# Who issues the first sequence's Q stack transfers: ScalarE in place of SyncE

## The chip, the cores and the metric

The kernel runs on the 8 cores of one Trainium2 chip. Each core works on its own 8 of the 64 sequences; no core waits for another. The metric is the device time of one execution in microseconds (us), that of the slowest core. Each core has five engines with an instruction queue of its own, worked off in order: TensorE (PE, matmuls), VectorE (DVE), ScalarE (ACT), GpSimd (POOL) and SyncE (SP), which only issues transfers. Transfers are carried out by 16 DMA engines that all the queues share.

## The reference, cut to what matters

One post-norm decoder layer on x of shape (64, 256, 256): self-attention with 16 heads of 16, a cross-attention to a context of 77 tokens, and a feed-forward with ternary weights, each followed by a residual sum and a layer norm, all in float32.

```python
q = split(x @ Wq.T + bq);  k = split(x @ Wk.T + bk);  v = split(x @ Wv.T + bv)
attn = softmax(where(causal, einsum('bhsd,bhtd->bhst', q, k) * scale, -inf))
x = layernorm(x + (attn @ v) @ Wp.T + bp)
x = layernorm(x + softmax(x @ ctx.T masked) @ ctx)
x = layernorm(x + x @ ternary(Wf).T)
```

## The kernel before, in words

Every engine runs a list of steps that is written out by hand as one string in `ORDER` (lines 56 to 121): a word is a step, `*4` repeats it, and the n-th appearance of a word is its n-th piece of work. Waits on semaphores sit inside the steps; an engine never leaves its list's order, so whatever stands behind a waiting instruction waits too.

A core's eight sequences n = 0 to 7 go through the layer in a software pipeline. For a sequence, the 256 features are two halves c = 0, 1 of eight heads each. The head of the pipeline is this:

- `xT_hi` (ACT, line 491) and `xT_lo` (DVE for n = 0, POOL from n = 1, line 271) split the transposed input into two parts of fewer bits.
- `qk` (PE, line 761) computes Q and K of one half in 12 matmuls, six for each (a row of line 761 with x12 is one such step); `v` computes V in 12. All write the one PSUM bank `ps_head`, so `qk` of the next sequence waits until ACT's `v_copy` (line 515) has emptied it, and it needs that sequence's `xT_lo`.
- Q and K are then cut into three bf16 parts: hi by ACT (`qk_hi`, line 501), middle by ACT (`qk_mid`, line 508) out of DVE's `rest` (line 634), low by DVE for n = 0 and POOL after that (line 285).
- The scores are one deep matmul of stacked parts: 16 rows of a head are laid six times over each other in `q_stack` as hi, hi, hi, middle, middle, low, and in `k_stack` in another order, so that one matmul sums six products of parts. Further rows hold the causal mask, and two rows the negated row maxima. The stacks are filled from `parts` by DMA, since the rows change partitions: six transfers for Q and six for K, each issued by `put` (line 279).
- `max` (PE, line 849; DVE's `maxr`, line 648) computes the scores once for their row maxima; `negmax`, `mT`, `mT_copy` (ACT, line 525) and SyncE's `mrow` (line 361) bring these into the Q stack; `st` (line 878), `exp`, `sel` and `av` are the second pass, softmax and the product with V.

For n = 0 the transfers are issued half by half: 64 KB each, the Q ones all on SyncE (`first_stack`), the K ones of hi and middle on GpSimd (`stack_k`), K's low one on SyncE. From n = 1 both halves go together, 128 KB each and all twelve on SyncE (`stack`), as soon as the second half of that part is there. There are three stack buffers. The tile `parts` is single: `qk_hi` of half c of sequence n waits in `need_stack` (line 222) until all stack transfers of the sequence before have landed, and so does the first `max` of a half. SyncE also issues, between these, the input loads (`load_x`, `load_xT`), the mask rows of the three buffers (`load_masks`, line 328) and the stores.

A transfer's issue takes its queue's time: SyncE starts its next one only when the last is handed over.

Of the kernel before, what the change touches and what calls it, by code (L numbers as in the profile page):

```python
# [47 lines left out]
QUERY_EXP = [MASK_HIGH - KEY_EXP[0]] + [MASK_LOW - e for e in KEY_EXP[:-1]]  # L48


PARTS = {"qk": 2, "qk_hi": 2, "rest": 2, "qk_mid": 2, "low": 2, "first_stack": 2, "stack_k": 2,
         "max": 12, "maxr": 12, "negmax": 2, "mT": 2,
         "mT_copy": 2, "mrow": 2, "st": 12, "exp": 12, "sel": 12, "av": 4, "y": 2, "div": 2, "ynT": 2, "ynT_hi": 2,
         "ynT_lo": 2}
# [15 lines left out]
    "scalar":  # L70
        "xT_hi w_hi*4 qk_hi qk_mid qk_hi qk_mid xT_hi v_copy qk_hi mT_copy xT_hi qk_mid qk_hi qk_mid v_copy exp*6 "
        "mT_copy qk_hi*2 qk_mid exp*4 qk_mid exp xT_hi exp xT_hi mT_copy v_copy qk_hi mT_copy exp*3 ynT_hi*2 qk_hi "
        "exp*5 qk_mid*2 exp*4 mT_copy xT_hi v_copy norm0 ynT_hi qk_hi exp mT_copy exp h1T_copy exp ynT_hi qk_hi exp "
        "qk_mid exp softmax exp*2 qk_mid exp p2T exp*4 mT_copy v_copy xT_hi ynT_hi norm0 qk_hi exp*3 mT_copy qk_mid "
# [34 lines left out]
def order(engine):  # L109
    found, times = [], {}  # L110
    for word in ORDER[engine].split():
        name, _, repeat = word.partition("*")
        for _ in range(int(repeat or 1)):
            i = times.get(name, 0)
            times[name] = i + 1
            found.append((name, *divmod(i, PARTS.get(name, 1))))
    return found


def decoder_layer(nc, x, xT, ctx_in, ctxT_in, weights, vectors, bp, out):  # L120
# [12 lines left out]
    with ExitStack() as ctx:  # L133
        def sb(name, shape, dt=F32):
            return ctx.enter_context(nc.sbuf_tensor(name, shape, dt))
# [4 lines left out]
        def sem(name):  # L140
            return ctx.enter_context(nc.semaphore(name))
# [32 lines left out]
        xT_hi = sb("xT_hi", [P, 2, EC, S], F32R)  # L174
        xT_lo = sb("xT_lo", [P, 2, EC, S], F32R)
        parts = sb("parts", [P, NPARTS, 2, EC, S], BF16)
        rest = sb("rest", [P, EC, 2, S])
# [38 lines left out]
        q_in, k_in = ([[sem(f"{n}_in{b}{c}") for c in range(EC)] for b in range(SBUF)] for n in "qk")  # L216
# [32 lines left out]
        def need_xT_lo(eng, n):  # L249
            if n == 0:  # L250
                eng.wait_ge(first_xT_lo_ok, 1)
            elif n > 0:
                if n > 0:
                    eng.wait_ge(xT_lo_ok, n)


        def need_low(eng, n, c):
            if n == 0:
                eng.wait_ge(first_low_ok, c + 1)
            elif n > 0:  # L260
                if 2 * (n - 1) + c + 1 > 0:
                    eng.wait_ge(low_ok, 2 * (n - 1) + c + 1)
# [12 lines left out]
        def put(eng, n, c, i, part, landed):  # L275
            chunks = slice(c, c + 1) if n == 0 else slice(0, EC)
            for at, of in enumerate((Q_PARTS, K_PARTS)[i]):
                if of == part:
                    eng.dma_start(stack[n % SBUF][i][DH * at:DH * at + DH, :, chunks, :], parts[:, part, i, chunks, :])\  # L279
                        .then_inc(landed, D)  # L280
# [10 lines left out]
        def run(engine, steps):  # L291
            for name, n, k in order(engine):
                steps[name](n, k)

        @block.sync
        def _(sp):

            def load_weights(i):
                sp.dma_start(w_raw[:, i], weights[:, i]).then_inc(w_in[i], D)

            def load_xT(n, k):
                need_xT_lo(sp, n - 2)
                sp.dma_start(xT_raw[:, n % 2], xT[n]).then_inc(xT_in[n % 2], D)
                if n == 0:
                    load_weights(0)
                    load_weights(1)
                    sp.dma_start(vecs[:, :, :], vectors[:, :, :]).then_inc(vecs_in, D)
                    load_weights(2)  # L310


            def load_x(n, k):
                if n + 1 - XBUF > 0:
                    sp.wait_ge(z_ok[0], n + 1 - XBUF)
                sp.dma_start(xt[:, n % XBUF], x[n].rearrange("(t p) e -> p t e", p=P)).then_inc(x_in[n % XBUF], D)


            def load_rest(n, k):
                load_weights(4)  # L320
                load_weights(3)
                sp.dma_start(bp_row[:, :], bp[:, :]).then_inc(bp_in, D)


            def load_masks(b, k):
                sp.wait_ge(cst, CONSTANTS)
                for i, first in enumerate((KROWS + 2, KROWS)):
                    sp.dma_start(stack[b][i][first:P].rearrange("p r c s -> p (r c) s"),
                                 mask_wide[i][first:P].rearrange("p k q -> p (k q)")
                                 .unsqueeze(1).to_broadcast([P - first, EC * R, S])).then_inc(mask_in[b], D)  # L330


            def load_ctx(n, k):
                if n - 1 > 0:
                    sp.wait_ge(mm_xav, n - 1)
                sp.dma_start(ctx_sb[:, n % 2], ctx_in[n]).then_inc(ctx_landed[n % 2], D)
                sp.dma_start(ctxT[:, n % 2], ctxT_in[n]).then_inc(ctx_landed[n % 2], D)


            def stack_parts(n, c):  # L340
                b = n % SBUF
                if UNITS * (n - SBUF + 1) > 0:
                    sp.wait_ge(mm_st, UNITS * (n - SBUF + 1))
                if n or c == 0:
                    if n == 0:
                        sp.wait_ge(cst, CONSTANTS)
                    sp.dma_start(stack[b][0][KROWS:KROWS + 2, :, :, :], zero_rows[:, :]).then_inc(q_in[b][c], D)
                for part, ready in enumerate((qk_hi_ok, mid_ok, None)):
                    if part == 2:
                        need_low(sp, n, c)  # L350
                    else:
                        sp.wait_ge(ready, 2 * n + c + 1)
                    put(sp, n, c, 0, part, q_in[b][c])
                    if n or part == 2:
                        put(sp, n, c, 1, part, k_in[b][c])


            def mrow(n, c):
                sp.wait_ge(mT_ok, 2 * n + c + 1)
                for t in range(T):  # L360
                    sp.dma_start(stack[n % SBUF][0][KROWS:KROWS + 2, :, c, t * P:(t + 1) * P],
                                 negmax_t[2 * R * t:2 * R * (t + 1), :]).then_inc(mrow_in[c], D)


            def store(n, k):
                sp.wait_ge(norm_ok[2], n + 1)
                sp.dma_start(out[n].rearrange("(t p) e -> p t e", p=P), o_sb[:, n % 2]).then_inc(out_done[n % 2], D)

            run("sync", dict(load_xT=load_xT, load_x=load_x, load_ctx=load_ctx, load_rest=load_rest, load_masks=load_masks,
                             first_stack=lambda n, k: stack_parts(0, k), stack=lambda n, k: stack_parts(n + 1, 1), mrow=mrow, store=store))  # L370
            for i in range(2):
                sp.wait_ge(out_done[i], D * (B // 2))
# [104 lines left out]
        def _(act):  # L477
# [30 lines left out]
                act.activation(parts[:, 1, :, c, :], rest[:, c], ACT.Copy).then_inc(mid_ok, 1)  # L508


            def v_copy(n, k):
                act.wait_ge(mm_v, n + 1)
                if 4 * (n - 1) > 0:
                    act.wait_ge(mm_av, 4 * (n - 1))
                act.activation(v_ext[:, n % 2, :, :, 0:DH].rearrange("p t h d -> p (t h) d"),
                               ps_head[:, :].rearrange("p (m d) -> p m d", d=DH), ACT.Copy).then_inc(v_ok, 1)
# [26 lines left out]
            def normalize(ln):  # L543
                def step(n, k):
                    z = ln_tiles[ln][:, n % 2]
                    act.wait_ge(shift_ok[ln], n + 1)
                    for t in range(T):
                        last = act.activation(z[:, t, :], z[:, t, :], ACT.Identity, bias=shift[:, n % 2, ln, t:t + 1],  # L548
                                              scale=rstd[:, n % 2, ln, t:t + 1])
                    last.then_inc(norm_ok[ln], 1)  # L550
                return step
# [21 lines left out]
            def h2T_high(n, k):  # L573
                act.wait_ge(mm_h2T, n + 1)
                act.activation(h2T_hi[:, n % 2].rearrange("p c s -> p (c s)"), ps_tail[n % 2][:, :], ACT.Copy)\
                    .then_inc(h2T_hi_ok, 1)

            run("scalar", dict(w_hi=w_high, xT_hi=x_high, qk_hi=qk_high, qk_mid=qk_middle, v_copy=v_copy, mT_copy=mT_copy,
                               exp=exp, ynT_hi=ynT_high, norm0=normalize(0), norm1=normalize(1),
                               h1T_copy=h1T_copy, softmax=softmax, p2T=p2T_copy, h2T_hi=h2T_high))  # L580

# [450 lines left out]
```

## Time and profile before

| | us |
|---|---|
| three timed runs | 249.15, 250.45, 250.9 (median 250.45) |
| profiled execution, its own time from the first to the last instruction: the span of its slowest core (core 2) | 248.4 |
| spans of the other cores in it | 246.6 to 248.0 |
| PE, DVE, POOL, ACT busy on core 2 | 193.8, 165.7, 142.0, 126.8 |
| chain that ended last, by engine | PE 32%, DMA 25%, SyncE's queue 19%, ACT 7%, DVE 7% |

The span runs from the first to the last instruction of the slowest core in one profiled execution. The timed runs include what lies around that: they stand 0.75 to 2.5 us above the span, the median 2.05 us. Times in the rows below count from the span's start. A row of the timeline that ends in x6 has merged six neighbouring instructions; the bracket at its end tells how long the engine sat idle before it and what ended that. "SPq" is SyncE's queue: a DMA row there is the issuing, not the moving of the data.

### The profile page before, as it was taken

Reading aid. Unit: us, or ns where it says so; the run is one execution under the profiler, and the core shown is the slowest. Engines: PE = TensorE matmul, PEld = TensorE weight load, DVE = VectorE, ACT = ScalarE, POOL = GpSimd, SP = SyncE. Lnnn points to the kernel's source line nnn. Section 1 sums busy time; section 2 is a strip of 40 time slices with the busy share of each in tenths; the row PEclk is TensorE's granted clock in tenths of the full one; section 3 lists DMA queues with packets and bytes.
Section 4 is the critical chain, followed back from the end, with each engine's and each line's share of the span. In section 5 each row is a group of like instructions: output and inputs, shape, how many; then the busy total and the mean of one; then the engine's idle time right before and its main releaser. Section 6 shows DMA issues by size and latency. Waiting matters only on the chain.

```text
span 248.4 us, 5278 instructions; the slowest of 8 cores (246.6 to 248.4 us)
## 1 busy us (share of the span) xinstructions
PE 193.8 (78%) x1836; PEld 150.7 (61%) x1840; DVE 165.7 (67%) x423; ACT 126.8 (51%) x285; POOL 142.0 (57%) x277
## 2 busy tenths in 40 slices
PE   7478668387659939997997997799769989779580
PEld 2266455265457738875975885678557767466270
DVE  4432754149446824886796998289749999887844
ACT  4332235138047625756785873187427788555410
POOL 7446093208917834664884698339527969841402
PEclk9756997979979985999999999589979999999857
DMA  6785869969926990896399299119941102110012
GB/s 151 216 161 110 154 190 117 130 114 121 123 30 137 116 106 7 104 119 76 70 128 193 54 126 122 17 46 131 118 97 53 44 4 67 30 42 1 26 61 84
DMA packets 26473, 23.58 MB, mean 95 GB/s; under 512 B 3238, under 2 KB 24623, under 8 KB 26447
## 3 DMA queue, kind: packets, MB, share of 16 engines
q1 hardware_dynamic: 26127, 22.59, 59.3%
q0 software_dynamic: 320, 0.66, 1.1%
q8 instruction: 15, 0.25, 0.5%
q14 instruction: 11, 0.09, 0.2%
HBM read 6.77 MB, written 2.10 MB: 36 GB/s over the span
## 4 chain that ended last, share of the span: by engine, by line
PE 32%; DMA 25%; SPq 19%; ACT 7%; DVE 7%; issue 6%; POOL 3%; DVEq 0%; POOLq 0%; ACTq 0%
SPq L279 16%; DMA q_stack<-parts 13%; DMA k_stack<-parts 6%; PE ps_head L761 6%; PE ps_st L878 5%; PE ps_max L849 5%; PE ps_av L903 3%; PE ps_tail L943 2%; PE ps_tail L980 2%; PE ps_tail L768 2%; DMA q_stack<-negmax_t 2%; DMA w_raw<-in_weights 2%; PE ps_tail L761 2%; POOL rstd L465 2%; ACT h L548 2%
## 5 line engine op out<-in xcount | busy, mean ns | idle before, releaser
L648 DVE TENSOR_REDUCE rowmax<-ps_max 128x2 f32<-128x512 f32 (+1 forms) x96 | 61.7, 678 | 42.7 <-PE ps_max L849 42.5
L411 POOL TENSOR_SCALAR_AFFINE_SELECT probs<-probs 128x256 f32<-128x256 f32 (+1 forms) x96 | 46.5, 498 | 45.9 <-ACT probs L533 44.9
L533 ACT ACTIVATE probs<-ps_st 128x512 f32<-128x512 f32 x96 | 54.1, 594 | 23.3 <-PE ps_st L878 23.2
L849 PE MATMUL ps_max<-k_stack,q_stack 128*128 128x128 bf16 (+1 forms) x384 | 36.6, 233 | 26.9 <-DMA q_stack<-parts 12.9
L849 PEld LDWEIGHTS ps_max<-k_stack,q_stack 128*128 128x128 bf16 (+1 forms) x384 | 26.4, 104 | 34.2 <-DMA q_stack<-parts 14.2
L878 PE MATMUL ps_st<-q_stack,k_stack 98*128 98x256 bf16 (+1 forms) x256 | 35.7, 264 | 2.8 <-DMA q_stack<-negmax_t 1.7
L465 POOL TENSOR_TENSOR rstd<-vareps,neg_half 128x2 f32<-128x2 f32 x24 | 17.2, 718 | 24.4 <-DVE negmean L717 24.4
L501 ACT ACTIVATE parts<-ps_head,vecs 128x256 bf16<-128x256 f32 x32 | 13.4, 468 | 32.9 <-DMA k_stack<-parts 20.2
L761 PE MATMUL ps_head<-xT_hi,wT_hi 128*128 128x256 f32 x64 | 21.8, 340 | 7.5 <-DVE rest L634 2.8
L903 PE MATMUL ps_av<-probs,v_ext 128*32 128x128 f32 (+1 forms) x512 | 26.6, 337 | 0.0
L878 PEld LDWEIGHTS ps_st<-q_stack,k_stack 98*128 98x128 bf16 x256 | 19.8, 105 | 9.6 <-ACT probs L533 3.4
L634 DVE SCALAR_TENSOR_TENSOR rest<-ps_head,vecs,parts 128x256 f32<-128x256 f32 x32 | 13.9, 477 | 16.2 <-ACT parts L501 16.2
L548 ACT ACTIVATE h<-h,shift,rstd 128x256 f32<-128x256 f32 x32 | 17.4, 592 | 6.7 <-POOL shift L468 6.6
L761 PEld LDWEIGHTS ps_head<-xT_hi,wT_hi 128*128 128x128 f32 x64 | 14.3, 223 | 10.7 <-issue 10.6
L761 PE MATMUL ps_head<-xT_lo,wT_hi 128*128 128x256 f32 x64 | 20.1, 313 | 0.0
L761 PE MATMUL ps_head<-xT_hi,wT_lo 128*128 128x256 f32 x64 | 19.9, 310 | 0.0
L903 PEld LDWEIGHTS ps_av<-probs,v_ext 128*32 128x32 f32 x512 | 14.0, 111 | 9.4 <-issue 1.9
L285 POOL TENSOR_TENSOR parts<-rest,parts 128x512 bf16<-128x512 f32 x14 | 16.1, 1162 | 0.4 <-ACT parts L508 0.3
L761 PEld LDWEIGHTS ps_head<-xT_lo,wT_hi 128*128 128x128 f32 x64 | 14.3, 224 | 0.0
L761 PEld LDWEIGHTS ps_head<-xT_hi,wT_lo 128*128 128x128 f32 x64 | 14.2, 222 | 0.0
L658 DVE STREAM_TRANSPOSE y_raw<-ps_av 128x512 f32<-128x512 f32 x16 | 11.4, 711 | 4.3 <-PE ps_av L903 4.1
L768 PE MATMUL ps_tail<-ident,h 128*128 128x128 f32 x64 | 10.7, 297 | 3.9 <-ACT h L548 3.5
(103 smaller groups left out, 416.9 us busy)
## 6 DMA issues: line engine op xcount, KB each, us to landing
q_stack<-parts SPq DMA_DIRECT2D x42, 128.0 KB
k_stack<-parts SPq DMA_DIRECT2D x42, 128.0 KB, 6.6
xT_raw<-in_xT SPq DMA_DIRECT2D x8, 256.0 KB, 4.8
xt<-in_x SPq DMA_DIRECT2D x8, 256.0 KB, 5.5
out<-o_sb SPq DMA_DIRECT2D x8, 256.0 KB, 2.2
w_raw<-in_weights SPq DMA_DIRECT2D x5, 256.0 KB, 4.8
k_stack<-mask_wide SPq DMA_DIRECT2D x3, 256.0 KB, 7.1
q_stack<-parts SPq DMA_DIRECT2D x12, 64.0 KB
```

What stands on the lines that cost most here:

```text
L279: eng.dma_start(stack[n % SBUF][i][DH * at:DH * at + DH, :, chunks, :], parts[:, part, i, chunks, :])\
L285: eng.tensor_tensor(out=parts[:, 2, :, c, :], in0=rest[:, c], in1=parts[:, 1, :, c, :], op=ALU.subtract)\
L411: pool.affine_select(out=part, in_=part, compare_op=ALU.is_ge, fill=0.0, base=0, pattern=[[0, heads], [1, P]], channel_multiplier=-1).then ...
L465: pool.tensor_tensor(out=rstd[:, b, ln], in0=vareps[:, b, ln], in1=neg_half[:, :], op=ALU.pow).then_inc(rstd_ok[ln], 1)
L533: act.activation(probs[:, g % 2, k % 6, :], ps_st[k % 2][:, :], ACT.Exp, scale=SCALE).then_inc(exp_ok, 1)
L548: last = act.activation(z[:, t, :], z[:, t, :], ACT.Identity, bias=shift[:, n % 2, ln, t:t + 1], scale=rstd[:, n % 2, ln, t:t + 1])
L648: dve.tensor_reduce(dst, ps_max[k % 2][:, :].rearrange("p (j c) -> p j c", c=cols), axis=AX.X, op=ALU.max, negate=True).then_inc(max_ok, 1)
L761: last = pe.matmul(dst, a, m, start=(at == 0), stop=(at == len(passes) - 1))
L768: last = pe.transpose(ps_tail[n % 2][:, (c * T + t) * P:(c * T + t + 1) * P], src[:, n % 2, t, c * P:(c + 1) * P], ident[:, :])
L849: last = pe.matmul(ps_max[k % 2][:, P * j:P * j + P], qs[0:depth, r, c, queries], ks[0:depth, r, c, keys], start=True, stop=True)
L878: last = pe.matmul(ps_st[k % 2][:, at:at + queries.stop - queries.start], ks[0:KROWS + 2, 4 * qq + j, c, keys], qs[0:KROWS + 2, 4 * qq + j ...
L903: last = pe.matmul(ps_av[HW * j:HW * j + HW, qq * S + kb * P:qq * S + S], v_ext[:, n % 2, kb, R * c + 4 * qq + j, :], pr, start=(kb == 0), ...
```

## The change: what it does

The ten Q transfers of hi and middle of the first sequence (three hi and two middle for each half) leave SyncE's `first_stack` and become two `stack_q` steps on ScalarE, both placed behind the second `qk_mid` and ahead of the second `xT_hi`. What is moved where to and on which semaphore its landing is counted stays the same.

```diff
     "scalar":
-        "xT_hi w_hi*4 qk_hi qk_mid qk_hi qk_mid xT_hi v_copy qk_hi mT_copy ...
+        "xT_hi w_hi*4 qk_hi qk_mid qk_hi qk_mid stack_q stack_q xT_hi v_copy qk_hi mT_copy ...
...
             def stack_parts(n, c):
...
-                    put(sp, n, c, 0, part, q_in[b][c])
+                    if n or part == 2:
+                        put(sp, n, c, 0, part, q_in[b][c])
                     if n or part == 2:
                         put(sp, n, c, 1, part, k_in[b][c])
...
+            def stack_q(n, c):
+                for part, ready in enumerate((qk_hi_ok, mid_ok)):
+                    act.wait_ge(ready, c + 1)
+                    put(act, 0, c, 0, part, q_in[0][c])
```

On ScalarE, at the end of the first sequence's Q and K parts, the order before was this (line 508 is `qk_mid`, 491 `xT_hi`, 515 `v_copy`, 501 `qk_hi`, 525 `mT_copy`):

```order
6 L501 ACTIVATE parts<-ps_head,vecs 128x256 x2
7 L508 ACTIVATE parts<-rest 128x2x256
8 L491 ACTIVATE xT_hi<-xT_raw 128x512
9 L515 ACTIVATE v_ext<-ps_head 128x32x16
10 L501 ACTIVATE parts<-ps_head,vecs 128x256 x2
11 L525 ACTIVATE negmax_t<-ps_av 32x128
```

Now, with the line numbers of the changed kernel:

```order
6 L502 ACTIVATE parts<-ps_head,vecs 128x256 x2
7 L509 ACTIVATE parts<-rest 128x2x256
8 L279 DMA q_stack<-parts 16x8x256 x10
9 L492 ACTIVATE xT_hi<-xT_raw 128x512
10 L522 ACTIVATE v_ext<-ps_head 128x32x16
11 L502 ACTIVATE parts<-ps_head,vecs 128x256 x2
```

Ten issues now stand ahead of the second sequence's `xT_hi` and the first sequence's `v_copy`.

On SyncE, from the first sequence's stack to the start of the second one's, the order before was this (line 328 is `load_masks`, 316 `load_x`, 305 `load_xT`, 361 `mrow`, 347 the zeros ahead of a stack):

```order
10 L347 DMA q_stack<-zero_rows 2x8x512
11 L279 DMA q_stack<-parts 16x8x256 x6
12 L279 DMA k_stack<-parts 16x8x256
13 L328 DMA q_stack<-mask_wide 30x16x256
14 L328 DMA k_stack<-mask_wide 32x16x256
15 L316 DMA xt<-in_x 128x2x256
16 L279 DMA q_stack<-parts 16x8x256 x6
17 L279 DMA k_stack<-parts 16x8x256
18 L316 DMA xt<-in_x 128x2x256 x2
19 L305 DMA xT_raw<-in_xT 128x512
20 L361 DMA q_stack<-negmax_t 2x8x128 x2
```

Now:

```order
11 L279 DMA q_stack<-parts 16x8x256
12 L279 DMA k_stack<-parts 16x8x256
13 L328 DMA q_stack<-mask_wide 30x16x256
14 L328 DMA k_stack<-mask_wide 32x16x256
15 L316 DMA xt<-in_x 128x2x256
16 L279 DMA q_stack<-parts 16x8x256
17 L279 DMA k_stack<-parts 16x8x256
```

Each of the two groups of six has shrunk to the low part alone; the rest of SyncE's list, and the lists of the other three engines, are as they were.

## Rows read from the trace of the kernel before

**Rows 1.** Cores: span and granted TensorE clock of the slowest and the fastest.

```profile
core 2: 248.4 us, clock 0.897
core 7: 246.6 us, clock 0.918
```

**Rows 2.** Chain of waits, core 2, first 70 us: start us, us, what.

```profile
13.79 2.92 PE ps_head L761 x12
...
19.11 0.55 SPq L279
...
40.89 0.60 SPq L279
...
41.53 8.19 DMA k_stack<-parts
...
52.12 2.39 PE ps_head L761 x12
```

**Rows 3.** Timeline of SyncE's queue: start us, us, issues.

```profile
12.76 6.90 SPq L279 DMA_DIRECT2D q_stack<-parts  x6
19.70 0.60 SPq L279 DMA_DIRECT2D k_stack<-parts  x1
...
23.62 5.21 SPq L279 DMA_DIRECT2D q_stack<-parts  x6
28.87 1.71 SPq L279 DMA_DIRECT2D k_stack<-parts  x1
...
32.27 1.42 SPq L361 DMA_DIRECT2D q_stack<-negmax_t  x2
33.73 0.61 SPq L347 DMA_DIRECT2D q_stack<-zero_rows  x1
34.39 1.90 SPq L279 DMA_DIRECT2D q_stack<-parts  x3
...
42.78 0.35 SPq L337 DMA_DIRECT2D ctxT<-in_ctxT  x1
```

**Rows 4.** Q issues of each half, then the second sequence's twelve: ns min/median/max, first and last start.

```profile
L279 SPq DMA_DIRECT2D q_stack<-parts x5: 597/603/907, 12.8 to 15.7; - x5
...
L279 SPq DMA_DIRECT2D q_stack<-parts x6: 597/608/1962, 23.6 to 28.2; - x6
...
L279 SPq DMA_DIRECT2D k_stack<-parts x6: 598/610/615, 36.3 to 41.5; - x6
```

**Rows 5.** Timeline of ScalarE, core 2.

```profile
18.52 0.63 ACT L508 ACTIVATE parts<-rest 128x512 bf16<-128x512 f32 x1 [0.94 <-DVE rest L634]
19.05 0.61 ACT L491 ACTIVATE xT_hi<-xT_raw 128x512 fp32r<-128x512 f32 x1
23.11 0.60 ACT L515 ACTIVATE v_ext<-ps_head 128x512 f32<-128x512 f32 x1 [3.45 <-PE ps_head L761]
...
30.39 0.27 ACT L525 ACTIVATE negmax_t<-ps_av 32x128 bf16<-32x128 bf16 x1 [3.99 <-PE ps_av L861]
...
32.50 0.84 ACT L501 ACTIVATE parts<-ps_head,vecs 128x256 bf16<-128x256 f32 x2 [0.80 <-DMA k_stack<-parts]
```

**Rows 6.** Timeline of GpSimd, core 2.

```profile
19.75 1.27 POOL L271 TENSOR_TENSOR xT_lo<-xT_raw,xT_hi 128x512 fp32r<-128x512 f32 x1 [3.88 <-ACT xT_hi L491]
20.96 2.60 POOL L279 DMA_DIRECT2D k_stack<-parts  x5
```

**Rows 7.** Timeline of TensorE: first and last of the second sequence's first `qk`, and two later rows.

```profile
23.86 0.36 PE L761 MATMUL ps_head<-xT_hi,wT_hi 128*128 128x256 f32 x1 [0.78 <-ACT v_ext L515]
...
25.24 0.28 PE L761 MATMUL ps_head<-xT_hi,wT_lo 128*128 128x256 f32 x1
...
31.79 0.28 PE L761 MATMUL ps_head<-xT_hi,wT_lo 128*128 128x256 f32 x1
...
49.97 0.71 PE L849 MATMUL ps_max<-k_stack,q_stack 128*128 128x128 bf16 x8 [4.51 <-DMA k_stack<-parts]
```

**Rows 8.** Stretches of core 2: us, PE busy (x), granted clock, DMA share, GB/s.

```profile
45.50:49.90 4.40, 0.00 (x0) 1.00 1.15 143
50.40:53.70 3.30, 3.30 (x27) 0.50 1.01 140
```

**Rows 9.** The same view, all engines (PE, PEld, DVE, ACT, POOL), while stack 1 fills.

```profile
42.20:49.70 7.50, 3.04 (x35) 2.38 (x35) 1.96 (x3) 1.52 (x4) 2.88 (x5) 1.00 1.16 130
```

**Rows 10.** Timeline of ScalarE on core 0: the same step as the last of group 5.

```profile
32.21 0.84 ACT L501 ACTIVATE parts<-ps_head,vecs 128x256 bf16<-128x256 f32 x2 [3.45 <-DMA k_stack<-parts]
```

More of the change, by code:

```diff
@@ L48 @@
 QUERY_EXP = [MASK_HIGH - KEY_EXP[0]] + [MASK_LOW - e for e in KEY_EXP[:-1]]
-PARTS = {"qk": 2, "qk_hi": 2, "rest": 2, "qk_mid": 2, "low": 2, "first_stack": 2, "stack_k": 2,
+PARTS = {"qk": 2, "qk_hi": 2, "rest": 2, "qk_mid": 2, "low": 2, "first_stack": 2, "stack_k": 2, "stack_q": 2,
          "max": 12, "maxr": 12, "negmax": 2, "mT": 2,
@@ L70 @@
     "scalar":
-        "xT_hi w_hi*4 qk_hi qk_mid qk_hi qk_mid xT_hi v_copy qk_hi mT_copy xT_hi qk_mid qk_hi qk_mid v_copy exp*6 "
+        "xT_hi w_hi*4 qk_hi qk_mid qk_hi qk_mid stack_q stack_q xT_hi v_copy qk_hi mT_copy xT_hi qk_mid qk_hi qk_mid v_copy exp*6 "
         "mT_copy qk_hi*2 qk_mid exp*4 qk_mid exp xT_hi exp xT_hi mT_copy v_copy qk_hi mT_copy exp*3 ynT_hi*2 qk_hi "
@@ L576, in h2T_high @@
                     .then_inc(h2T_hi_ok, 1)
-            run("scalar", dict(w_hi=w_high, xT_hi=x_high, qk_hi=qk_high, qk_mid=qk_middle, v_copy=v_copy, mT_copy=mT_copy,
+            run("scalar", dict(stack_q=stack_q, w_hi=w_high, xT_hi=x_high, qk_hi=qk_high, qk_mid=qk_middle, v_copy=v_copy, mT_copy=mT_copy,
                                exp=exp, ynT_hi=ynT_high, norm0=normalize(0), norm1=normalize(1),
```

## The prediction, made before the changed kernel was run

> **What bounds the kernel now.** I began with the spans of the cores: all eight lie within 1.8 us, the slowest at 248.4 us [rows 1], so one core tells the story. Then the chain of waits of its first 70 us [rows 2]. From 19.11 to 42.14 us the chain lies in SyncE's queue without a break (the issues of line 279 from the first of these rows to 40.89, and the last one at 41.53); then 8.19 us until that transfer has landed; then TensorE starts on the second sequence at 49.97, after 4.51 us of idling for just this landing [rows 7]. From there to the end the order of work is fixed, so I take a shift of this landing as a shift of the end, one for one.
>
> The timeline of SyncE's queue [rows 3] shows where its time goes: about 0.64 us from one stack issue to the next (the twelve of stack 1 run from 34.39 to 42.14 us, 7.75 us). The issue itself takes 0.60 us at the median and up to 1.96 us [rows 4]. So the queue looks like the bound. But two further things stand beside it. First, the twelve transfers of stack 1 move 1.5 MB at a DMA share of 1.16 and 130 GB/s [rows 9]: from the first issue (34.39) to the last landing (41.53 + 8.19 = 49.72) go 15.3 us, twice the 7.75 us of issuing, so there the DMA engines set the time and what counts is when the first hi part is issued. Second, that first issue waits for ScalarE's `qk_hi` of the second sequence's second half, which ends at 32.50 + 0.84 = 33.34 [rows 5]; SyncE, with `mrow` and the zeros ahead, gets there at 34.39 [rows 3]. The queue is thus only 1.05 us late.
>
> **What the change takes off SyncE.** The first half's five Q issues (12.76 to 16.25) cost nothing today: SyncE then waits for the low part until 19.11 [rows 2, 3]. The second half's five are 23.62 to 28.83 less the low one, about 4.6 us [rows 3]. K's low part then leaves 4.6 us earlier. `qk_hi` starts at 32.50, having waited 0.80 us for that landing; TensorE is done at 31.79 + 0.28 = 32.07 [rows 5, 7], so 0.4 us can be had there, and the 1.05 us of lateness besides: **1.4 us at most** on this core, as long as TensorE is where it is now.
>
> **What it puts on ScalarE.** The ten issues stand behind the second `qk_mid`, which starts at 18.52, and ahead of the second sequence's `xT_hi` at 19.05 [rows 5]. No row shows what an issue costs on ScalarE. The nearest are SyncE's rows for the same ten transfers: 0.64 us each in a row without a stall, and 0.81 us as they stood, with the stalls (3.49 + 4.6 us over ten). The cheapest issue in these rows is 0.35 us, of another, smaller transfer (`ctxT`) [rows 3]. Nothing in the trace excludes a still lower price. I take 0.645, since it is the same transfer issued in the same way; ends 0.35 and 0.81. Ten take 6.5 us, and the queue behind them moves as follows on core 2.
> - `xT_hi` starts at 18.55 + 6.5 = 25.05 in place of 19.05, ends at 25.66.
> - `v_copy` follows and is done by 26.3 (was 23.71). Not the last to be ready.
> - GpSimd's `xT_lo` needs `xT_hi`: 0.09 us later it runs its 1.27 us [rows 6] and ends at 27.0.
> - TensorE's `qk` of the second sequence needs both: it starts at 27.05 in place of 23.86 [rows 7], **3.2 us later**.
> - TensorE has then idled since 23.1, some 4 us. Before, it idled from 45.5 to 49.9 us, and in the stretch after that the granted clock was 0.50, the 1.2 GHz level [rows 8]. The same step of 12 matmuls took 2.92 us at that level [rows 2] and 25.24 + 0.28 - 23.86 = 1.66 us at the full one [rows 7]. I add the difference once: **1.26 us**.
> - From there to the end of the second `qk` nothing waits for anything else (row maxima, `mT`, `rest`), so it ends at 32.07 + 4.45 = 36.5. Its `qk_hi` no longer waits for K's landing: 36.54 to 37.38, in place of 33.34.
> - SyncE: `mT_copy` ends at 30.66 + 4.45 = 35.1 [rows 5]; `mrow` and the zeros take 2.1 us [rows 3], so it is free at 37.2 and hi leaves at 37.4 in place of 34.39: **3.0 us later**.
>
> **What is hidden.** GpSimd's five K transfers of the second half stand behind `xT_lo`, so they go from 20.96 [rows 6] to 27.0, the last issued at 29.1. With landings like the 3.5 and 8.2 us of other stack transfers (28.87 to 32.34, and 41.53 to 49.72) they are there by 32.6 to 37.3; `max` needs them at 36.5. That covers all but the slow end, worth 0.8 us. The first half's Q, issued from 18.55 to 21.8, must be there for the first `max` at 28.6; by the same landings it is there at 25.3 to 30.0. TensorE's work up to the landing slips by 4.45 us and stays within the 4.51 + 3.0 us that it idles ahead of it [rows 7].
>
> **The sum.** 15.3 us after the first hi issue the last part has landed, at 52.7 in place of 49.7. Against the profiled execution: 248.4 + 3.0 = 251.4 us of span. The median of the timed runs stands 2.05 us above that span, so 250.45 + 3.0 = **253.5 us**. At 0.645 us without the lower clock it is +1.75 (252.2); at 0.81 us an issue with the lower clock +4.7 (255.2). A price of 0.35 us belongs to the first rival.
>
> The Trainium skill (Perfetto Trace Analysis, Optimization Strategies of Optimizing DMA Performance) says that where the issuing sequencer is solid with descriptor generation, spreading transfers over the engines that can issue may help; by that rule the 1.4 us would be had, and more on other cores. The rows agree on the solid queue from 19.11 to 42.14 us; that the place chosen on ScalarE is ahead of work that TensorE waits for is what makes my sum come out the other way.
>
> **Rivals.**
> 1. *ScalarE's issues are cheap, and it is not slower.* `qk` keeps its start if ScalarE's ten issues end by 21.9 (27.05 - 23.86 = 3.2 us less), that is at 0.33 us each or below; break-even lies at 0.47 us if the clock stays full and 0.34 us if it falls. Then the 1.4 us come in: 250.45 - 1.4 = 249.0. For it: some issues take 0.35 us, and core 0 idles 3.45 us for the K landing [rows 10], so other cores would gain more. Against it: all stack issues took 0.60 [rows 4]. 13%.
> 2. *SyncE and ScalarE issue in turn, not side by side.* From 19.11 SyncE has nine issues of its own to make (two low parts of each half, masks, three `xt`), 0.6 to 1.7 us each [rows 2, 3]. If each of ScalarE's waits for one of these, its ten end some 5 to 8 us later and everything behind too: about 260. For it: issues of 1.56 to 1.96 us while the queue is loaded [rows 4]; against it: none of the twelve of stack 1 is over 0.62. 12%. The Trainium skill (Perfetto Trace Analysis, DMA Instruction — HWDGE) has such a mechanism: the generator of descriptors is shared and locked while one sequencer uses it. No row here can show it, since only SyncE uses that path before.
> 3. *The landing absorbs it.* The data path may be the real limit from 19 to 50 us, the same bytes being moved either way, so that a later first issue meets emptier engines and the last landing hardly moves: 250.5. Against it: 15.3 us from first issue to last landing is 11 steps of 1.08 us plus one unloaded landing, with nothing left to catch up. 15%.
>
> **Chances and range.** The forecast with its bounds (252.2 to 255.2) has 60%. The likeliest gives 253.5. The range, 249.9 to 258.0, leaves out the greater part of rival 1 and rival 2. A measurement of this kernel tells about 1%, 2.5 us, from no change. Faster by over 1%: only if rival 1 reaches all cores fully, 7%. Within 1% (247.95 to 252.95): most of rivals 1 and 3 and the lower third of the forecast, 36%. Slower by over 1%: the rest of the forecast and rival 2, 57%.
>
> **What the profile after would show.** On ScalarE ten issues from 18.6 to about 25 us, each near 0.6 us; `xT_hi` at 25; TensorE's line 761 starting near 27 with the lower granted clock; SyncE idle ahead of `mrow`; first hi issue of stack 1 near 37.4, last landing near 52.7, and the same distance from there to the end, 198.7 us. I am wrong if ScalarE's issues take 0.35 us or less, if they take over 0.9 us, or if the end does not follow the landing.

## The result, and the profile after

The changed kernel takes **257.47 us** (median of five runs, 256.16 to 257.55) where the kernel before takes 250.81 on the same chip (249.15 to 251.11): ratio 1.0266, 95% interval 1.0230 to 1.0302, or 6.7 us slower. The forecast was +3.0, its range ended at 258.0. The sign and the chain came as forecast, but the cost was more than double. Some executions of any of these kernels fall into a slower state of the chip; all times and ratios here are of the others.

In the profiled execution the spans are these (core, us from first to last instruction, granted TensorE clock):

```profile
core 2: 254.2 us, clock 0.904
...
core 5: 254.3 us, clock 0.892
...
core 7: 250.6 us, clock 0.919
```

Before, the slowest was core 2 with 248.4 us and the fastest core 7 with 246.6 [rows 1]. Every core became longer, by 3.3 to 6.6 us. This execution was the quickest of the five (256.16 us), so its rows show 5.9 us of longer span, not the whole 6.7. Core 2 is followed here, since it reaches the changed place at the same time as before: its second `qk_mid` starts at 18.35 us, and started at 18.52 [rows 5]. In the changed kernel `qk_hi` has line 502, `qk_mid` 509, `xT_hi` 492, `v_copy` 522, `mT_copy` 532, `qk` 768, `max` 856.

The timeline of ScalarE on core 2, after (columns as in [rows 5]; "ACTq" is ScalarE's queue of DMA issues):

```profile
18.35 0.63 ACT L509 ACTIVATE parts<-rest 128x512 bf16<-128x512 f32 x1 [0.94 <-DVE rest L641]
18.36 8.55 ACTq L279 DMA_DIRECT2D q_stack<-parts  x10
26.95 0.63 ACT L492 ACTIVATE xT_hi<-xT_raw 128x512 fp32r<-128x512 f32 x1 [7.98 <-issue]
...
37.45 0.27 ACT L532 ACTIVATE negmax_t<-ps_av 32x128 bf16<-32x128 bf16 x1 [4.66 <-PE ps_av L868]
...
40.35 0.84 ACT L502 ACTIVATE parts<-ps_head,vecs 128x256 bf16<-128x256 f32 x2 [1.59 <-PE ps_head L768]
```

The bracket of `xT_hi` reads "issue": ScalarE sat idle for 7.98 us for nothing but its own queue. `xT_hi` started at 19.05 before and starts at 26.95 now. The last line is the second sequence's second `qk_hi`. It waited for K's landing before; now it waits for TensorE, and starts at 40.35 in place of 32.50.

What the 8.55 us consist of stands in the chain of waits of core 2 (start us, us, what; the "issue" pieces of 0.03 to 0.04 us between two issues are left out):

```profile
19.04 0.61 ACTq L279
...
19.68 0.86 ACTq L279
...
21.22 0.62 ACTq L279
...
21.88 1.15 ACTq L279
...
23.05 1.88 ACTq L279
...
24.96 0.62 ACTq L279
...
27.67 1.27 POOL xT_lo L271
...
28.99 2.93 PE ps_head L768 x12
...
37.42 2.91 PE ps_head L768 x12
...
41.22 0.60 SPq L279
...
48.34 8.45 DMA k_stack<-parts
```

Seven of the ten issues (the first, from 18.36 on, among them) cost 0.61 to 0.65 us; one takes 0.86, one 1.15 and one 1.88. Then comes the forecast's own sequence: `xT_lo`, the second sequence's first `qk` at 28.99 (23.86 before [rows 7]), and the second half's `qk` at 37.42, both at 2.9 us in place of 1.66. The first hi transfer of stack 1 leaves at 41.22, 6.8 us later than the 34.39 of [rows 3], and the last one has landed at 48.34 + 8.45 = 56.79.

SyncE's queue of the same core (start us, us, issues):

```profile
19.02 0.61 SPq L279 DMA_DIRECT2D q_stack<-parts  x1
...
20.31 0.92 SPq L328 DMA_DIRECT2D q_stack<-mask_wide  x1
21.28 0.86 SPq L328 DMA_DIRECT2D k_stack<-mask_wide  x1
22.18 0.95 SPq L316 DMA_DIRECT2D xt<-in_x  x1
23.25 1.75 SPq L279 DMA_DIRECT2D q_stack<-parts  x1
...
37.75 1.41 SPq L362 DMA_DIRECT2D q_stack<-negmax_t  x2
```

SyncE has been freed as intended: its list is done before 30 us, and `mrow` waits until 37.75 for ScalarE's `mT_copy`. That freedom has no use, since what SyncE must send next does not exist yet.

Two stretches of core 2 show the clock (columns: us, then busy time of PE, PEld, DVE, ACT and POOL, granted clock, DMA share, GB/s):

```profile
25.00:32.00 7.00, 3.01 (x15) 2.92 (x16) 0.00 (x0) 1.16 (x3) 3.82 (x6) 0.50 1.17 179
32.00:41.00 9.00, 8.14 (x48) 5.90 (x46) 4.65 (x8) 2.75 (x7) 3.12 (x5) 0.50 0.44 90
```

On this core the clock is at 0.50, the 1.2 GHz level, not only for the one `qk` that follows TensorE's idling, but for the whole of the 16 us up to the end of the second one. And the DMA share falls from 1.17 to 0.44: the data path has room, while the parts that it would carry next are not made yet.

### The profile page after: what moved, and what is told of

Its sections match the earlier page's. It is cut to its first block, busy times and chain, and to the rows that moved or that the text cites. A ratio compares the mean times of both kernels' runs of the same rounds, so it can differ in the third digit from the quotient of the medians.

```text
span 254.3 us, 5284 instructions; the slowest of 8 cores (250.6 to 254.3 us)
## 1 busy us (share of the span) xinstructions
PE 194.4 (76%) x1840; PEld 152.0 (60%) x1840; DVE 166.1 (65%) x423; ACT 126.9 (50%) x285; POOL 141.8 (56%) x277
## 4 chain that ended last, share of the span: by engine, by line
PE 32%; DMA 24%; SPq 14%; DVE 8%; ACT 8%; issue 6%; POOL 3%; ACTq 3%; DVEq 0%; POOLq 0%
SPq L279 14%; DMA q_stack<-parts 13%; DMA k_stack<-parts 9%; PE ps_head L768 9%; PE ps_max L856 5%; PE ps_st L885 4%; PE ps_av L910 3%; ACTq L279 3%; DVE rowmax L655 3%; PE ps_tail L775 2%; ACT parts L502 2%; DMA w_raw<-in_weights 2%; PE ps_tail L950 2%; PE ps_tail L987 2%; POOL rstd L466 2%
## 5 line engine op out<-in xcount | busy, mean ns | idle before, releaser
L856 PE MATMUL ps_max<-k_stack,q_stack 128*128 128x128 bf16 (+1 forms) x384 | 37.2, 235 | 25.6 <-DMA q_stack<-parts 10.9
L885 PE MATMUL ps_st<-q_stack,k_stack 98*128 98x256 bf16 (+1 forms) x256 | 35.8, 264 | 2.6 <-DMA q_stack<-negmax_t 1.6
L768 PE MATMUL ps_head<-xT_hi,wT_hi 128*128 128x256 f32 x64 | 23.2, 362 | 14.7 <-POOL xT_lo L271 8.6
L768 PEld LDWEIGHTS ps_head<-xT_hi,wT_hi 128*128 128x128 f32 x64 | 15.6, 243 | 17.2 <-POOL xT_lo L271 8.8
L641 DVE SCALAR_TENSOR_TENSOR rest<-ps_head,vecs,parts 128x256 f32<-128x256 f32 x32 | 13.9, 477 | 15.6 <-ACT parts L502 15.6
L768 PE MATMUL ps_head<-xT_lo,wT_hi 128*128 128x256 f32 x64 | 21.4, 335 | 0.0
L768 PE MATMUL ps_head<-xT_hi,wT_lo 128*128 128x256 f32 x64 | 21.2, 331 | 0.0
L768 PEld LDWEIGHTS ps_head<-xT_lo,wT_hi 128*128 128x128 f32 x64 | 15.8, 246 | 0.0
L768 PEld LDWEIGHTS ps_head<-xT_hi,wT_lo 128*128 128x128 f32 x64 | 15.7, 245 | 0.0
L271 POOL TENSOR_TENSOR xT_lo<-xT_raw,xT_hi 128x512 fp32r<-128x512 f32 x7 | 8.9, 1271 | 11.7 <-ACT xT_hi L492 11.7
```

The costliest lines, as they stand in the source:

```text
L768: last = pe.matmul(dst, a, m, start=(at == 0), stop=(at == len(passes) - 1))
L856: last = pe.matmul(ps_max[k % 2][:, P * j:P * j + P], qs[0:depth, r, c, queries], ks[0:depth, r, c, keys], start=True, stop=True)
L885: last = pe.matmul(ps_st[k % 2][:, at:at + queries.stop - queries.start], ks[0:KROWS + 2, 4 * qq + j, c, keys], qs[0:KROWS + 2, 4 * qq + j ...
```

## Experiments

The theories, as the expectations name them: **A**, the loss is ScalarE's queue being held at that place and what follows from it on TensorE; **B**, two engines that issue transfers hinder each other; **C**, the data path sets when the half's parts have landed, whoever issues. The copies and idle matmuls of some kernels are added work that nobody reads; nothing is left out. Ratios are against the kernel before, run on the same chip at the same time; "+x us" is ratio - 1 times the 250.8 us of before.

### Hold ScalarE without moving an issue

The kernel before, all issues on SyncE, with twelve copies that nobody reads at the place of the ten issues:

```diff
-... qk_mid xT_hi v_copy qk_hi ...
+... qk_mid fill xT_hi v_copy qk_hi ...
+def fill(n, k):
+    for i in range(12):
+        act.activation(filler[:, :, :], w_raw[:, 0], ACT.Copy).then_inc(fill_ok, 1)
+        act.wait_ge(fill_ok, i + 1)
```

> All Q issues stay on SyncE as in the kernel before; ScalarE gets twelve copies that nobody reads, at the place where the change put its ten issues (some 8.2 us). Theory A (the change costs what it blocks on ScalarE, whoever issues): the second sequence's first qk starts near 28 to 29 us, the first hi issue of stack 1 near 39.5 to 41, time 256 to 258 us. Rival B (the cost comes from the transfers themselves: a second queue beside SyncE's, Q parts landing later): 250.5 to 252 us, since none of the transfers has moved.

257.99 us, ratio 1.0303 (1.0255 to 1.0352), +7.6 us. ScalarE's timeline on core 2:

```profile
19.01 7.89 ACT L514 ACTIVATE filler<-w_raw 128x512 f32<-128x512 f32 x12
26.93 0.63 ACT L492 ACTIVATE xT_hi<-xT_raw 128x512 fp32r<-128x512 f32 x1
```

`xT_hi` starts within 0.02 us of where the change puts it, no transfer has changed its issuer, and the loss is that of the change: the intervals overlap. The held queue is enough. It is also the first sign that taking the issues off SyncE gives nothing back: here SyncE still has all of them, and the difference to the change is too small to tell.

### Half the block

Only the second half's five go to ScalarE, at the same place; the first half's stay on SyncE. Beside the change:

```diff
-if n or part == 2:
+if n or part == 2 or c == 0:
     put(sp, n, c, 0, part, q_in[b][c])
...
-... qk_mid stack_q stack_q xT_hi ...
+... qk_mid stack_q xT_hi ...
```

> Only the second half's five Q issues move to ScalarE, at the place of the change; the first half's five stay on SyncE where it idles. Theory A: the block is 3.2 us without stalls and some 5 with them, xT_hi starts at 21.5 to 23.5, the second sequence's first qk at 23.9 to 25.7; stack 1 starts between 0.5 us earlier and 2 us later than before: 250.3 to 253.5 us. Rival B: half the transfers moved, half the loss, 254 us.

251.23 us, ratio 1.0018 (0.9988 to 1.0048). Core 2:

```profile
17.41 3.81 ACTq L279 DMA_DIRECT2D q_stack<-parts  x5
21.27 0.63 ACT L492 ACTIVATE xT_hi<-xT_raw 128x512 fp32r<-128x512 f32 x1 [3.23 <-issue]
```

A block of 3.8 us costs nothing that can be told; one of 8.5 costs 6.7. So the price isn't proportional. As the rows of before suggest, a short block lies in time that the kernel spent waiting for K's landing and for SyncE [rows 5, 10]; this kernel also frees SyncE of five issues, and the run does not tell the two apart.

### The five behind the work that TensorE needs

The same five, but after `xT_hi` and `v_copy`, where they hold up nothing of the second sequence's first `qk`:

```diff
-... qk_mid stack_q xT_hi v_copy qk_hi mT_copy ...
+... qk_mid xT_hi v_copy stack_q qk_hi mT_copy ...
```

> The second half's five Q issues on ScalarE, but behind xT_hi and v_copy, where TensorE waits for nothing of ScalarE. Theory A: qk starts as before, K's low part lands 3 to 4.6 us earlier, the first hi issue of stack 1 is 1.4 us (core 2) or more earlier: 248 to 249.8 us. Rival C (the data path, not the issuing, sets stack 1): 250.8 us, no change. Rival B: 252 to 254 us.

250.41 us, ratio 0.9987 (0.9962 to 1.0012). Theory A's gain did not come, nor B's loss. ScalarE and SyncE on core 3:

```profile
23.14 4.72 ACTq L279 DMA_DIRECT2D q_stack<-parts  x5
...
34.84 0.84 ACT L502 ACTIVATE parts<-ps_head,vecs 128x256 bf16<-128x256 f32 x2 [3.13 <-DMA q_stack<-parts]
```

```profile
23.66 2.10 SPq L279 DMA_DIRECT2D q_stack<-parts  x1
```

`qk_hi` now waits 3.13 us for Q's landing where it waited for K's. Both queues stall at the same time, one issue of ScalarE's five taking 1.98 us beside SyncE's 2.10. The relief that the forecast allowed for ("1.4 us at most") was not to be had by moving these five. A landing ends the wait, as C has it; but the issues were slow as well (ScalarE's five took 4.72 to 6.94 us over the cores), so this run doesn't tell a full data path from stalled issues. The Trainium skill (DMA: Bandwidth & Descriptors, Issuing engines are not separate DMA queues) says that starting transfers from several engines saves only the time of the sequencer that starts them, since all run on the same 16 engines; this run agrees, with no gain at a ratio of 0.9987.

### Keep TensorE busy while it waits

The changed kernel with 28 idle matmuls ahead of the second sequence's first `qk`:

```diff
+if n == 1 and c == 0:
+    stay_warm(ps_st[1], 28)
```

> The changed kernel, with 28 matmuls of idle data on TensorE ahead of the second sequence's first qk, while it would wait for ScalarE. Theory A with the clock as the missing part: this qk takes 1.7 us in place of 2.93, the second one 1.7 on every core: 254 to 256 us. Rival D (the lower clock costs nothing, other waits end last): 257.5 us. If the 28 matmuls themselves run at the lower level they outlast the wait by some us, and the time is 258 to 260.

255.94 us, ratio 1.0225 (1.0180 to 1.0270), +5.6 us against the +6.7 of the change; the intervals overlap, so for the chip a gain is not shown. Core 2, the stretch that was at 0.50 throughout, and ScalarE:

```profile
25.00:32.00 7.00, 6.45 (x43) 3.72 (x41) 1.11 (x2) 1.95 (x4) 3.83 (x6) 1.00 1.18 179
```

```profile
18.31 8.53 ACTq L279 DMA_DIRECT2D q_stack<-parts  x10
...
37.83 0.84 ACT L502 ACTIVATE parts<-ps_head,vecs 128x256 bf16<-128x256 f32 x2 [1.04 <-DMA k_stack<-parts]
```

With the full clock `qk_hi` starts at 37.83 in place of 40.35, 2.5 us earlier, after a wait of 1.04 us for GpSimd's K transfers. These stand behind `xT_lo` and so are late by the whole block: the cover that the forecast named for them ("all but the slow end") is used up as soon as TensorE is quick. Core 4 fell to the low clock all the same (its second `qk` took 2.90 us) and had the longest span, 254.2 us. So this run sizes the clock's part on a core, not for the chip.

### Where the stalled issues come from

The stalls of 1.15 and 1.88 us on ScalarE, and SyncE's of 1.75, begin after SyncE has sent the two mask transfers (240 and 256 KB, line 328). Eight runs moved these, and with them the first `xt` load (256 KB). First to later, behind both halves' stacks, in the changed kernel, in the one before, with the five behind `v_copy`, and with idle matmuls (22) in the changed one:

```diff
-load_masks first_stack load_masks load_x first_stack load_x*2 load_xT
+load_masks first_stack first_stack load_masks load_x load_x*2 load_xT
```

> The changed kernel, with SyncE's mask rows of stack 1 (496 KB) and the first xt load behind the first sequence's last stack transfers, not between them. Theory A (issues stall on either queue when the data path is loaded with the masks): ScalarE's ten issues take 6.4 to 6.8 us in place of 8.1 to 8.7, without one over 1 us, the second sequence's first qk starts 2 us earlier; 255 to 256 us. Rival B (two queues hold each other up): SyncE still issues beside ScalarE, the stalls stay, 257.5 us.

> The kernel before, with all Q issues on SyncE; only the mask rows of stack 1 and the first xt load go behind the first sequence's last stack transfers. Theory C (the bytes in flight, not the issuing, make the first sequence's second half late): K's low part lands near 27 to 28 us in place of 31 to 32.5, the first hi issue of stack 1 is 1 to 3 us earlier: 247.5 to 249.5 us. Rival (SyncE's issue time alone, or the masks then collide with stack 1): 250.5 us or more.

> The second half's five Q issues on ScalarE behind v_copy, and the masks later on SyncE. Theory C: with the data path free the relief of SyncE is worth something or nothing beside the masks' move alone: 247.5 to 250 us, no better than with the masks moved and all issues on SyncE, since ScalarE issues the five later than SyncE could. Rival (issuing is the bound): 1 to 3 us better than that kernel.

> The changed kernel with both terms taken out that the forecast sized too small: the masks later (issues at 0.645 us) and 22 idle matmuls on TensorE (the full clock). If these two are the whole of the difference, stack 1 starts near 36 us and the time is 251.5 to 253.5 us, the forecast's sum without its clock term; if something else is missing it stays above 255.

| kernel | us | ratio | 95% interval |
|---|---|---|---|
| change, masks later (two executions) | 256.89 | 1.0261 | 1.0208 to 1.0314 |
| before, masks later | 250.03 | 0.9974 | 0.9945 to 1.0002 |
| five behind `v_copy`, masks later | 252.55 | 1.0080 | 1.0048 to 1.0113 |
| change, masks later, idle matmuls | 258.15 | 1.0311 | 1.0281 to 1.0342 |

All four missed the range that was expected of them. SyncE's queue is so much shorter in the changed kernel that "later" was only 1.3 us, well inside the ten issues of ScalarE. Core 2 of the last of the four: SyncE, then the ten (ns min/median/max, first and last start), then the two slowest of them in the chain of waits:

```profile
21.60 0.92 SPq L328 DMA_DIRECT2D q_stack<-mask_wide  x1
```

```profile
L279 ACTq DMA_DIRECT2D q_stack<-parts x10: 610/630/1457, 18.3 to 25.8; - x10
```

```profile
23.18 1.13 ACTq L279
...
24.35 1.46 ACTq L279
```

The stall went along with the masks: the first slow issue begins 1.58 us after the first mask issue (23.18 against 21.60), and began 1.57 us after it in the change (21.88 against 20.31). It stayed in the block, which took 8.0 to 8.6 us over the cores. Nor did the idle matmuls keep all cores at the full clock. Neither suspected cost was removed, so the first and the last run say nothing on its size. In the third the five of ScalarE stand between 19 and 28 us and the second `qk_hi` starts at 30.8 to 35.8, so Q is still late; it came out 0.8% slower than before, which neither C nor its rival expected. The kernel before with that order can't be told from the one before, where C expected a gain; its SyncE still stalls, now at the loads behind the masks (three in 2.85 us on core 0).

Then to earlier, both mask pairs and the first `xt` ahead of the first half's stack, so that they are out well before ScalarE's ten:

```diff
-load_masks first_stack load_masks load_x first_stack load_x*2 load_xT
+load_masks*2 load_x first_stack*2 load_x*2 load_xT
```

> The changed kernel, with the mask rows of stack 1 and the first xt load ahead of the first sequence's stack on SyncE, where that queue idles. Theory A (issues stall on either queue after the masks have gone out): ScalarE's ten issues take 6.4 to 6.8 us, none over 1 us, the second sequence's first qk starts near 27 us, 255 to 256 us. Rival B (two queues hold each other up): the stalls stay at the same issues, 257.5 us.

255.02 us, ratio 1.0189 (1.0150 to 1.0229), +4.7 us. Core 2, the ten by size and ScalarE's timeline:

```profile
L279 ACTq DMA_DIRECT2D q_stack<-parts x10: 612/620/883, 18.4 to 24.6; - x10
```

```profile
18.38 6.79 ACTq L279 DMA_DIRECT2D q_stack<-parts  x10
25.22 0.63 ACT L492 ACTIVATE xT_hi<-xT_raw 128x512 fp32r<-128x512 f32 x1 [6.21 <-issue]
```

The issue of 1.88 us is gone on all cores (the longest of any core is 0.88), the block is 6.8 us, the forecast's 6.5 within 0.3. SyncE issues beside it (core 2):

```profile
19.04 0.61 SPq L279 DMA_DIRECT2D q_stack<-parts  x1
...
21.66 1.11 SPq L316 DMA_DIRECT2D xt<-in_x  x2
```

The four stack issues there take 0.55 to 0.61 us each and the two loads 1.11 together, so two issuing engines alone do not stall each other: B is out. Whether the masks alone do it or the `xt` load too was not tested; in the change the first slow issue (21.88) begins before that load's issue (22.18).

> The kernel before with the masks of stack 1 and the first xt load ahead of the first stack, all issues on SyncE. Theory C (bytes in flight make the second half late): SyncE issues the second half from 20.4 us without a stall, K's low part lands near 27 us, so qk_hi waits for TensorE alone and stack 1 starts 1 to 3.5 us earlier: 247 to 249.5 us. Rival (the masks delay the first half's Q instead, needed by the first max): 250.5 us or more.

254.55 us, ratio 1.0168 (1.0129 to 1.0208). This control for the order came out as its rival had it. SyncE stalls at the early masks and at the load behind them (in the run above too, 1.92 and 2.74 us on core 2), but here the first half's Q stands behind them (core 3, SyncE, then TensorE's first `max`):

```profile
12.79 1.88 SPq L328 DMA_DIRECT2D k_stack<-mask_wide  x1
14.71 3.08 SPq L316 DMA_DIRECT2D xt<-in_x  x1
...
18.59 3.76 SPq L279 DMA_DIRECT2D q_stack<-parts  x6
22.39 0.60 SPq L279 DMA_DIRECT2D k_stack<-parts  x1
```

```profile
29.13 1.01 PE L849 MATMUL ps_max<-k_stack,q_stack 128*128 128x128 bf16 x8 [6.41 <-DMA k_stack<-parts]
```

On this core the stack's first half leaves at 18.59 where it left at 12.59 before, K's low part behind it at 22.39 (17.77 before), and the first `max` waits 6.41 us for K's landing. In these runs, then, the stall follows what was sent just before, on whichever queue issues next. In the changed kernel only the low parts stand behind those masks on SyncE, K's leaves at 18.89 on core 3, and on no core does the first `max` wait for a landing. With this order on both sides the change costs 0.5 us (255.02 against 254.55), which can't be told from nothing: what it costs depends on what stands around it.

> The second half's five Q issues on ScalarE at the place of the change, masks early. Theory A: a block of 3.2 us without stalls, the second sequence's first qk at 23.4 to 23.9 us on every core, 1 to 2.5 us later than with all on SyncE and masks early: 249.5 to 251 us. Rival (issuing on SyncE is the bound): better than that kernel by 1 us or more.

254.37 us, ratio 1.0157 (1.0116 to 1.0199), a miss with the same cause: the first half's Q is back on SyncE, and the first `max` comes at 27.9 to 29.5 us (20.7 to 25.4 before).

> The changed kernel with the masks early and 28 idle matmuls on TensorE during its wait for ScalarE. If the stalls and the lower clock are all that the forecast's sum lacked, ScalarE's ten issues take 6.5 us, qk starts near 27 us at the full clock, stack 1 starts 1.5 to 2.5 us later than in the kernel before: 252 to 253.5 us. If something else is missing: 255 us or more.

The changed kernel with both, the early masks and 28 idle matmuls: 252.85 us, ratio 1.0111 (1.0061 to 1.0161), +2.8 us, as expected. Core 2:

```profile
17.30 7.62 ACTq L279 DMA_DIRECT2D q_stack<-parts  x10
```

```profile
25.00:31.00 6.00, 4.21 (x36) 2.79 (x35) 2.04 (x4) 1.93 (x4) 3.83 (x6) 1.00 1.07 204
31.00:36.00 5.00, 3.84 (x33) 2.87 (x34) 2.43 (x5) 2.04 (x5) 2.01 (x4) 1.00 0.09 14
```

Both stretches are at full clock, and the two `qk` take 1.69 and 1.66 us.

### The account

| kernel | block on core 2, us | both `qk` on core 2, us | against before |
|---|---|---|---|
| the change | 8.55 | 2.93 + 2.91 | +6.7 us |
| and masks early | 6.79 | 2.93 + 2.07 | +4.7 us |
| and idle matmuls too | 7.62 | 1.69 + 1.66 | +2.8 us |
| five on ScalarE, not ten | 3.81 | 1.70 + 1.66 | +0.5 us, not told from 0 |

Some 2 us of the 6.7 go with the early masks, another 2 with the idle matmuls, and 2.8 stay with ten issues at that place. Each of these has an interval of about 1 us either way: the first step is barely clear of noise, the second alone is not, and the two together are. So they are rough sizes and not exact shares. Also, the early order changes more than the stalls: its own cost or gain in the changed kernel (in the kernel before it cost 4.2 us) is inside the first step and inside the 2.8.

## Why the prediction was right and wrong

The chain of the forecast held; two terms of its sum were too small. The ten issues took 8.55 us where it had 6.5, and the lower clock cost 3.1 us where it had 1.26. That the range still held the time is luck: the bounds that the sum itself gave end at 255.2.

- **The place of the bound: right, but not one for one.** The end follows the landing of stack 1. From the first hi issue to the last landing go 56.79 - 41.22 = 15.6 us (15.3 before), and from there to the end of core 2's span 197.4 us (198.7 before). On this core 1.3 us come back behind the landing. Over the eight cores the landing came 4.4 to 7.3 us later and the end 3.3 to 6.6; the two differ by up to 2.6 us on one core.
- **The chain: right.** Ten issues, `xT_hi`, `xT_lo`, `qk`, second `qk`, `qk_hi`, stack 1: each link stands in the chain of waits, and the kernel with the copies shows that the first of them alone brings the loss.
- **"I take 0.645" for each issue: the wrong end of the bounds.** The plain issue cost 0.62 us, but the ten took 8.55, or 0.86 each, above even the upper end of 0.81. The rows had both: SyncE's own ten with its stalls gave 0.81. The sum left the stalls out, as if they belonged to SyncE's queue and would stay there. The runs with the masks moved show that it comes behind what was sent with the masks, to the issues on either queue. ScalarE issues just when SyncE used to stall. This puts 2.05 us on the block, 1.9 on `qk`'s start after the 0.17 us by which core 2 was earlier.
- **"I add the difference once": mis-sized.** The first `qk` took 2.93 us as forecast (2.92). But with the clock still at 0.50, the stretch to the second `qk` took 37.42 - 31.92 = 5.50 us where it took 30.41 - 25.52 = 4.89 before, and the second `qk` 2.91 in place of 1.66: 1.27 + 0.61 + 1.25 = 3.1 us, not 1.26. Over the cores this differs: cores 0, 2 and 5 had a slow second `qk` (2.1 to 2.9 us), the other five about 1.68.
- **The sum then closes.** On core 2 `qk` starts 5.13 us later; with 1.27, 0.61 and 1.25 this gives 8.26 us at the end of the second `qk`. Before, 2.32 us lay between that end and the first hi issue (34.39 - 32.07), now 0.89; so 8.26 - 1.43 = 6.83, as the queue shows. Of the miss of 3.8 us there, half is stalled issues and half the clock. This is one core of one execution; the split for the chip is no finer than the account above.
- **"1.4 us at most" of relief: only as slack.** The delay ate it up, which the sum had in it; as a gain it did not come when five went behind `v_copy`. (The rule of the Trainium skill that the forecast names stands in Perfetto Trace Analysis, DMA Optimizations: spreading transfers "may help". Here it did not, at a ratio of 0.9987.)
- **What is hidden: right, barely.** K's late half did not show in the changed kernel, and cost 1.04 us as soon as TensorE was quick again.
- **Rival 1** (cheap issues) is out at 0.62 us each. **Rival 2** (in turn) is out: at 19.02 and 19.04 us SyncE and ScalarE start issues that take 0.61 us each. The Trainium skill (Perfetto Trace Analysis, DMA Instruction — HWDGE) tells of a generator locked for exclusive use; here the plain issues of both queues cost side by side what they cost alone, while stalls like these come with one queue alone as well. A small lengthening stays unexplained: K's mask issue took 0.86 us on core 2, and 0.65 before. Yet its price was nearer than my sum to what came. **Rival 3** (the landing absorbs it) is out for the change at 15.6 us; for the five behind `v_copy` it stays possible.

What stays open: what in the chip makes an issue wait behind the masks' transfers, and what set the landing with the five behind `v_copy`. The runs show when the stall occurs and that it strikes both queues, not where it waits.

## What to carry to other kernels

A DMA issue is an instruction in its engine's ordered queue: moving it to an engine with idle time is free only if nothing behind it there is waited for within the sum of the issues, and a short block can vanish in slack that a long one overruns. Price moved issues by how they ran at that time of the program, stalls included, since here a stall belonged to what had been sent just before and not to the engine that issued. When a delay empties TensorE, every step that may follow at the low clock has to be priced, not the first alone.

## What the hardware showed that was not expected

- A 64 KB stack transfer costs ScalarE 0.61 to 0.63 us to issue (medians of eight cores), what it costs SyncE (0.60 [rows 4]), and both queues issue side by side at that rate.
- After the 496 KB of mask rows issues stall: on core 2 of the change, the issue of ScalarE that began 1.57 us after the first mask issue (21.88 against 20.31) took 1.15 us and the next 1.88; with the masks sent 1.3 us later the stall began 1.58 us after the first of them; on SyncE the load behind the early masks took 3.08.
- On core 2 the granted clock stayed at 0.50 through the whole stretch from 25 to 41 us, though TensorE was busy for 8.14 of the last 9 us of it.
